# Laying out twice-used SBUF memory at round addresses in an eight-core spectral graph kernel

## The chip, the cores and the metric

The kernel runs on all 8 cores of one Trainium2 chip. Every core executes the same program on its own eighth of the output rows and never talks to the others. The time of a run is the device time of the slowest core in microseconds. One execution was also taken by the hardware profiler; its trace has times from the first instruction of a core (the span), and the page shown is that of the slowest core, core 0.

## The reference

Two layers on 4096 nodes with 128 features, both through the same 4096 x 4096 matrix `adj`:

```
h = relu(layernorm(x))
x = x + adj @ (exp(-evals * t)[:, None] * (adj.T @ h))      # spectral diffusion
h = relu(layernorm(x))
w = where(adj < 1, exp(-(1/adj - 1)**2 / 0.5), 0)
x = x + w @ (h @ W + B)                                     # message passing
```

All of it is float32. The matrix is 64 MB, and each core needs all of it twice: once in natural order for `adj.T @ h`, and once turned, for the product with the scaled spectrum.

## The kernel before

**Stages.** A core first forms the spectrum (SPECTRUM units): the strips of `adj` come as tiles of 128 x 1024 floats (512 KB, 4 KB in each partition), 128 of them, in four segments. Then it forms the diffusion (DIFFUSE units) chunk by chunk, 512 nodes at a time; chunk 0 is the core's own and is made from the `own` copy kept on the way, the other seven chunks read 112 tiles of the turned matrix. In between it makes the message weights out of `own` (the WEIGHT steps on VectorE and ScalarE), and the MESSAGE units multiply them with the normed rows `h2`. A column of ones at the end of each row of `h2` (129 columns a tile) gives the sum of the weights that the bias needs.

**One split unit.** For most units the float32 tile `raw` is split in two: ScalarE rounds it into `hi` (L683), VectorE subtracts, `lo = raw - hi` (L813), and TensorE makes six matmuls of 512 columns: twice the pair `hi` with the high and with the low part of the still operand (L903, L904), then two of `lo` with the high part (L909). The still operands are `node_hi`/`node_lo` in the SPECTRUM stage and `s_hi`/`s_lo` in the DIFFUSE stage. Some units are "whole": plain float32 matmuls straight from `raw` (L896).

**Order.** One list, UNITS, sets the order on every engine: ScalarE, VectorE and TensorE walk it, and SP issues the loads in the same order. `raw` is a ring of 10 slots; a load waits until the slot's last reader is done. After the last SPECTRUM unit (H_END) memory is given out a second time: `node_hi` and `node_lo` (16,384 bytes a partition each) are no longer read, and on top of them lie `h2`, two more slots of the raw ring (`more_raw`) and two more low-part slots (`more_lo`). All first uses of these wait for the end of H_END: the loads at L559, the low-part slots at L495, the ones of `h2` at L586; those lines are not touched by the diff. In the SPECTRUM stage the three low-part slots are `lo_slot` and the last 4 KB of `s_hi` and of `s_lo`, which are not filled yet.

**Addresses.** Tensors are given addresses one behind another, in the order of the statements; leaving the `with` of `node_hi` and `node_lo` gives their memory back. In bytes of a partition, by the sizes in the code: `raw` 0, `hi` 40,960, `own` 61,440, `x` 126,976, `node_hi` 143,360, `node_lo` 159,744 (to 176,128). All of these are multiples of 2,048. Then, over the nodes: `h2` 143,360 (32 x 129 x 4 = 16,512 bytes), `more_raw` 159,872, `more_lo` 168,064, `s_hi` 176,256, `s_lo` 191,616, `s_whole` 206,976, `lo_slot` 208,000, `work` 212,096, `rows` 220,288 and small ones behind it. Every address from `more_raw` on is 128 bytes past a multiple of 1,024.

Of the kernel before, what the change touches and what calls it, by code (L numbers as in the profile page):

```python
# [9 lines left out]
F32R = mybir.dt.float32r  # L10
# [10 lines left out]
P = 128  # L21
N = 4096
C = 128
TILES = N // P
# [8 lines left out]
UNIT = PIECES * BANK  # L33
# [7 lines left out]
LO = 3  # L41
# [102 lines left out]
MORE_RAW = 2  # L144
# [117 lines left out]
def build_program():  # L262
# [12 lines left out]
    def sb(name, shape, dtype=F32):  # L275
        return ctx.enter_context(nc.sbuf_tensor(name, shape, dtype))
# [11 lines left out]
            nc.sbuf_tensor("node_lo", [P, TILES, C], F32R) as node_lo:  # L288
        pass

    h2 = sb("h2", [P, TILES, C + 1])

    more_raw = sb("more_raw", [P, MORE_RAW, UNIT])

    more_lo = sb("more_lo", [P, LO - 1, UNIT], F32R)

    s_hi = sb("s_hi", [P, TILES - len(WHOLE_K), C], F32R)
    s_lo = sb("s_lo", [P, TILES - len(WHOLE_K), C], F32R)
# [684 lines left out]
```

How the kernel before makes its waits and increments, by code:

```python
    def wait_own(eng, g):  # L452
        strip = g * STRIPS // GROUPS
        last = max(n for n, u in enumerate(KEPT) if UNITS[u][3] == strip)
        by_dve = sum(n <= last for n in KEPT_BY_DVE)
        eng.wait_ge(dve_kept, by_dve)
        eng.wait_ge(act_kept, last + 1 - by_dve)
# [1 line left out]
    def wait_kept(eng, n):  # L460
        by_dve = sum(k <= n for k in KEPT_BY_DVE)
        if n in KEPT_BY_DVE:
            eng.wait_ge(dve_kept, by_dve)
        else:
            eng.wait_ge(act_kept, n + 1 - by_dve)
# [9 lines left out]
    def wait_source(eng, u):  # L476
        if UNITS[u][0] == MESSAGE:
            eng.wait_ge(weight_done, PARTS * UNITS[u][1] + UNITS[u][2] + 1)
        elif is_own(u):
            wait_own(eng, UNITS[u][2])
        else:
            eng.wait_ge(raw_here[RAW_SLOT[NTH_LOADED[u]]], 16 * RAW_USE[NTH_LOADED[u]])
# [1 line left out]
    def wait_hi_slot(eng, u):  # L487
        if NTH_SPLIT[u] >= HI:
            eng.wait_ge(unit_used, SPLIT[NTH_SPLIT[u] - HI] + 1)
# [4 lines left out]
    def wait_lo_slot(eng, u):  # L495
        if u in moved:
            eng.wait_ge(unit_used, H_END + 1)
        elif NTH_SPLIT[u] >= LO:
            eng.wait_ge(unit_used, SPLIT[NTH_SPLIT[u] - LO] + 1)
# [1 line left out]
    def wait_hi(eng, u):  # L503
        eng.wait_ge(hi_done, NTH_SPLIT[u] + 1)
# [1 line left out]
    def wait_lo(eng, u):  # L506
        eng.wait_ge(lo_done, NTH_SPLIT[u] + 1)
# [1 line left out]
    def wait_split(eng, u):  # L509
        if is_whole(u):
            eng.wait_ge(unit_used, u + 1)
        else:
            wait_lo(eng, u)
```

## Time and profile before

| what | value |
|---|---|
| three runs | 438.48, 438.65, 440.14 us; median 438.65 |
| the profiled execution: time of the slowest core | 442.23 us |
| its span on core 0 (slowest) | 440.7 us |
| spans of the eight cores | 436.3 to 440.7 us |
| TensorE busy (core 0) | 423.5 us, 96% of the span |
| VectorE busy | 357.4 us, 81% |
| ScalarE busy | 352.0 us, 80% |
| GpSimd busy | 0.9 us |
| moved by DMA | 128.84 MB, mean 292 GB/s |

The busy time of an engine is the time in which one of its instructions ran. TensorE's matmuls are pipelined, so a matmul's shown duration (about 0.4 us for 512 columns) overlaps the next one; the distance between two starts is what a matmul costs. A wait row names who waited, and what ended the wait.

### The profile page before, as it was taken

The page shows a single profiled execution, that of the slowest core. Times are in us where ns is not written, and L with a number is a line of the kernel's source. Part 1 is how long each engine was busy: PE and PEld are TensorE (multiplying, and loading weights), DVE is VectorE, ACT ScalarE, POOL GpSimd, SP SyncE. Part 2 cuts the span into 40 slices and gives each one's busy share as a digit, 9 for nine tenths or more (in the row PEclk, how much of TensorE's full clock was granted, in tenths as well). Part 3 has the DMA queues.
Part 4 walks back from the last instruction along what each step waited for, and adds up shares of the span by engine and source line. Part 5 has one row for each costly group of instructions (what it writes and reads, how often), then busy time and mean ns, then how long its engine had stood idle before and what let it go on. Part 6 is the DMA issues. An engine that isn't in the chain of part 4 may idle for free.

```text
span 440.7 us, 7495 instructions; the slowest of 8 cores (436.3 to 440.7 us)
## 1 busy us (share of the span) xinstructions
PE 423.5 (96%) x1938; PEld 327.2 (74%) x1938; DVE 357.4 (81%) x507; ACT 352.0 (80%) x442; POOL 0.9 (0%) x9
## 2 busy tenths in 40 slices
PE   1998999999999999999999999999999999999997
PEld 1544556778888887888886788677878888787796
DVE  1634746898899998999997999999897989979921
ACT  2564766779999997989999799998797988979721
POOL 0000000000000000000000000000000000000000
PEclk9999999999999999999999999999999999999999
DMA  7999999999999999999879969999999999998000
GB/s 218 314 327 343 324 326 331 343 318 329 297 289 335 344 317 277 302 323 349 308 263 297 316 228 319 348 326 337 327 331 336 342 311 332 314 319 307 1 1 26
DMA packets 36185, 128.84 MB, mean 292 GB/s; under 512 B 4272, under 2 KB 4784, under 8 KB 36144
## 3 DMA queue, kind: packets, MB, share of 16 engines
q1 hardware_dynamic: 36144, 128.35, 88.6%
q8 instruction: 18, 0.29, 0.3%
q14 instruction: 23, 0.19, 0.2%
HBM read 128.07 MB, written 0.26 MB: 291 GB/s over the span
## 4 chain that ended last, share of the span: by engine, by line
PE 82%; DMA 10%; DVE 3%; ACT 2%; issue 2%; DVEq 0%; ACTq 0%; SPq 0%
PE ps L909 22%; PE ps L904 21%; PE ps L903 21%; DMA raw<-adj_nat 9%; PE ps L896 7%; PE ps L879 6%; PE ps L924 3%; PE ps L836 1%; DMA x<-x_in 1%; ACT hi L683 1%; ACT own L610 1%; DVE s_lo L813 1%; DVE more_lo L813 1%; DVE own L801 0%; PE ps L951 0%
## 5 line engine op out<-in xcount | busy, mean ns | idle before, releaser
L683 ACT ACTIVATE hi<-raw 128x1024 fp32r<-128x1024 f32 x194 | 199.5, 1052 | 39.6 <-DMA raw<-adj_nat 20.5
L903 PE MATMUL ps<-hi,s_hi 128*128 128x512 f32 x240 | 98.5, 411 | 0.0
L904 PE MATMUL ps<-hi,s_lo 128*128 128x512 f32 x240 | 94.1, 392 | 0.0
L903 PE MATMUL ps<-hi,node_hi 128*128 128x512 f32 x214 | 87.9, 411 | 0.7 <-ACT hi L683 0.7
L813 DVE TENSOR_TENSOR lo_slot<-raw,hi 128x1024 fp32r<-128x1024 f32 x66 | 80.5, 1219 | 7.3 <-ACT hi L683 5.8
L904 PE MATMUL ps<-hi,node_lo 128*128 128x512 f32 x214 | 84.6, 395 | 0.0
L813 DVE TENSOR_TENSOR more_lo<-raw,hi 128x1024 fp32r<-128x1024 f32 x59 | 70.9, 1216 | 13.9 <-PE ps L909 12.2
L903 PEld LDWEIGHTS ps<-hi,s_hi 128*128 128x128 f32 x240 | 45.1, 188 | 11.4 <-issue 1.7
L904 PEld LDWEIGHTS ps<-hi,s_lo 128*128 128x128 f32 x240 | 45.1, 188 | 11.2 <-issue 1.7
L903 PEld LDWEIGHTS ps<-hi,node_hi 128*128 128x128 f32 x214 | 40.2, 188 | 13.8 <-issue 5.7
L813 DVE TENSOR_TENSOR s_hi<-raw,hi 128x1024 fp32r<-128x1024 f32 x34 | 41.5, 1222 | 9.9 <-ACT hi L683 8.5
L813 DVE TENSOR_TENSOR s_lo<-raw,hi 128x1024 fp32r<-128x1024 f32 x35 | 42.8, 1222 | 6.9 <-ACT hi L683 4.8
L904 PEld LDWEIGHTS ps<-hi,node_lo 128*128 128x128 f32 x214 | 40.2, 188 | 10.2 <-issue 1.4
L909 PE MATMUL ps<-more_lo,s_hi 128*128 128x512 f32 x146 | 46.0, 396 | 1.1 <-DVE more_lo L813 1.1
L896 PE MATMUL ps<-raw,own 128*128 128x512 f32 x84 | 40.2, 615 | 1.9 <-ACT own L610 1.4
L909 PEld LDWEIGHTS ps<-more_lo,s_hi 128*128 128x128 f32 x146 | 27.2, 188 | 8.3 <-issue 2.2
L879 PEld LDWEIGHTS ps<-h,own 128*128 128x128 f32 x256 | 29.4, 191 | 0.4
L879 PE MATMUL ps<-h,own 128*128 128x129 f32 x256 | 29.5, 275 | 0.0
L896 PEld LDWEIGHTS ps<-raw,own 128*128 128x128 f32 x84 | 16.0, 196 | 17.4 <-issue 16.6
L924 PE MATMUL ps<-ident,raw 128*128 128x128 f32 x128 | 17.5, 282 | 8.1 <-DMA raw<-adj_nat 8.1
L909 PE MATMUL ps<-lo_slot,node_hi 128*128 128x512 f32 x76 | 24.0, 397 | 1.0 <-DVE lo_slot L813 0.9
L909 PE MATMUL ps<-lo_slot,s_hi 128*128 128x512 f32 x76 | 24.1, 397 | 0.4 <-DVE lo_slot L813 0.4
(75 smaller groups left out, 482.7 us busy)
## 6 DMA issues: line engine op xcount, KB each, us to landing
raw<-adj_nat SPq DMA_DIRECT2D x128, 512.0 KB, 9.8
raw<-adj_t SPq DMA_DIRECT2D x94, 512.0 KB, 8.8
more_raw<-adj_t SPq DMA_DIRECT2D x18, 512.0 KB, 8.2
x<-x_in SPq DMA_DIRECT2D x3, 512.0 KB, 15.3
x<-x_in SPq DMA_DIRECT2D x2, 256.0 KB, 5.9
out<-x SPq DMA_DIRECT2D x2, 128.0 KB, 1.7
w_sb<-w_in SPq DMA_DIRECT2D x1, 64.0 KB, 5.5
b_sb<-b_in SPq DMA_DIRECT2D x1, 64.0 KB, 7.3
```

The costliest lines, as they stand in the source:

```text
L610: last = nc.scalar.activation(dst[:, i], src[:, i], func, bias=shift[:, p, i:i + 1], scale=rstd[:, p, i:i + 1])
L683: nc.scalar.activation(hi_of(u), source(u), ACT.Copy).then_inc(hi_done, 1)
L813: nc.vector.tensor_tensor(lo_of(u), source(u), hi_of(u).bitcast(F32), ALU.subtract).then_inc(lo_done, 1)
L836: last = nc.tensor.transpose(ps[:, dst, i * P:(i + 1) * P], src(i), ident[:, :])
L879: last = nc.tensor.matmul(ps[:, SUM_BANK + half * count + i, :C + 1], source(u)[:, tile_at:tile_at + P], h2[:, BLOCK * a + PIECES * b + k, :],
L896: last = nc.tensor.matmul(ps[:, bank, :], still, source(u)[:, i * BANK:(i + 1) * BANK], start=first, stop=stop)
L903: nc.tensor.matmul(ps[:, bank, :], still_hi[:, tile, :], moving, start=first, stop=False)
L904: nc.tensor.matmul(ps[:, bank, :], still_lo[:, tile, :], moving, start=False, stop=False)
L909: last = nc.tensor.matmul(ps[:, bank, :], still_hi[:, tile, :], lo[:, i * BANK:(i + 1) * BANK], start=False, stop=stop)
L924: last = nc.tensor.transpose(ps[:, keep_bank(n) + j // BLOCK, j % BLOCK * P:(j % BLOCK + 1) * P], raw_of(v)[:, j * P:(j + 1) * P], ident[: ...
```

## The change

`h2` is moved behind the two rings and given a memory of its own that is filled up to a multiple of 256 floats (1 KB), of which it uses the first 4,128 floats. `more_raw` and `more_lo` come first.

```
-    h2 = sb("h2", [P, TILES, C + 1])
-
     more_raw = sb("more_raw", [P, MORE_RAW, UNIT])
-
     more_lo = sb("more_lo", [P, LO - 1, UNIT], F32R)
+
+    h2_memory = sb("h2_memory", [P, -(-TILES * (C + 1) // 256) * 256])
+    h2 = h2_memory[:, :TILES * (C + 1)].rearrange("p (t c) -> p t c", c=C + 1)
```

By the sizes: `more_raw` 143,360, `more_lo` 151,552, `h2` 159,744 (17,408 bytes given out), `s_hi` 177,152, `s_lo` 192,512, `s_whole` 207,872, `lo_slot` 208,896, `work` 212,992, `rows` 221,184. All are multiples of 1,024, and `more_raw`, `more_lo`, `lo_slot` and `work` are multiples of 4,096 like `raw` and `hi`. Everything behind `h2` lies 896 bytes higher. No instruction, wait, loop or size of a tile changes.

## Rows read from the trace of the kernel before

**Rows 1.** Spans and granted clock of some cores.
```profile
core 0: 440.7 us, clock 1.000
core 2: 436.3 us, clock 1.000
core 5: 437.9 us, clock 1.000
```

**Rows 2.** The ones of `h2`, written when H_END ends: core 0, then core 2.
```profile
L586 POOL MEMSET h<- x1: 159/159/159, 236.9 to 236.9; 128x32 f32 x1
...
L586 POOL MEMSET h<- x1: 158/158/158, 232.5 to 232.5; 128x32 f32 x1
```

**Rows 3.** Busy time by stretch, core 0; columns named in the first line.
```profile
core 0: us, PE busy (x) PEld busy (x) DVE busy (x) ACT busy (x) POOL busy (x), PEclk, DMA share, GB/s
0.00:96.00 96.00, 83.40 (x291) 50.62 (x292) 55.36 (x138) 58.31 (x95) 0.77 (x8) 1.00 0.97 317
96.00:236.00 140.00, 140.00 (x658) 114.51 (x657) 127.82 (x118) 129.79 (x141) 0.00 (x0) 1.00 0.97 310
236.00:246.00 10.00, 9.06 (x43) 6.93 (x42) 9.16 (x10) 8.05 (x10) 0.16 (x1) 1.00 1.00 305
246.00:300.00 54.00, 53.41 (x229) 41.51 (x229) 53.68 (x74) 50.84 (x63) 0.00 (x0) 1.00 0.92 310
300.00:420.00 120.00, 120.00 (x577) 96.88 (x576) 106.65 (x152) 100.78 (x126) 0.00 (x0) 1.00 0.86 291
```

**Rows 4.** Who TensorE waited for: first 96 us, then the rest (core 0).
```profile
PE ps L924 <- DMA raw<-adj_nat: 8.1, 1, 8.1
...
PE ps L909 <- DVE more_lo L813: 1.1, 2, 0.6
PE ps L944 <- ACT rows L689: 0.4, 1, 0.4
PE ps L909 <- DVE lo_slot L813: 0.4, 1, 0.4
```

**Rows 5.** TensorE in time: a SPECTRUM unit, then a DIFFUSE unit (start, us).
```profile
100.83 0.39 PE L903 MATMUL ps<-hi,node_hi 128*128 128x512 f32 x1
...
101.75 0.62 PE L909 MATMUL ps<-s_lo,node_hi 128*128 128x512 f32 x2
102.21 0.39 PE L903 MATMUL ps<-hi,node_hi 128*128 128x512 f32 x1
...
320.85 0.39 PE L903 MATMUL ps<-hi,s_hi 128*128 128x512 f32 x1
...
321.77 0.63 PE L909 MATMUL ps<-more_lo,s_hi 128*128 128x512 f32 x2
322.23 0.60 PE L836 MATMUL ps<-ident,rows 128*128 128x128 f32 x4
```

**Rows 6.** Matmuls of split units by operands: busy us, mean ns; idle before.
```profile
L904 PE MATMUL ps<-hi,s_lo 128*128 128x512 f32 x240 | 94.1, 392 | 0.0
L904 PE MATMUL ps<-hi,node_lo 128*128 128x512 f32 x214 | 84.6, 395 | 0.0
L909 PE MATMUL ps<-more_lo,s_hi 128*128 128x512 f32 x146 | 46.0, 396 | 1.1 <-DVE more_lo L813 1.1
```

**Rows 7.** VectorE and ScalarE by operands: busy us, mean ns; idle before.
```profile
L813 DVE TENSOR_TENSOR more_lo<-raw,hi 128x1024 fp32r<-128x1024 f32 x59 | 70.9, 1216 | 13.9 <-PE ps L909 12.2 <-ACT hi L683 1.7
L813 DVE TENSOR_TENSOR more_lo<-more_raw,hi 128x1024 fp32r<-128x1024 f32 x12 | 14.5, 1218 | 0.0
L751 DVE TENSOR_TENSOR node_lo<-own,node_hi 128x512 fp32r<-128x512 f32 x8 | 5.5, 692 | 10.4 <-ACT node_hi L626 10.4
L773 DVE TENSOR_TENSOR s_lo<-work,s_hi 128x512 fp32r<-128x512 f32 x7 | 4.5, 684 | 0.0
L683 ACT ACTIVATE hi<-raw 128x1024 fp32r<-128x1024 f32 x194 | 199.5, 1052 | 39.6 <-DMA raw<-adj_nat 20.5 <-PE ps L909 18.6
L683 ACT ACTIVATE hi<-more_raw 128x1024 fp32r<-128x1024 f32 x18 | 18.6, 1050 | 4.1 <-PE ps L909 4.1
L626 ACT ACTIVATE node_hi<-own 128x512 fp32r<-128x512 f32 x8 | 5.0, 630 | 0.7
L652 ACT ACTIVATE s_hi<-work 128x512 fp32r<-128x512 f32 x7 | 4.1, 621 | 1.0 <-DVE work L762 1.0
```

**Rows 8.** Loads of the DIFFUSE stage: count, KB each, median us to landing.
```profile
raw<-adj_t SPq DMA_DIRECT2D x94, 512.0 KB, 8.8
more_raw<-adj_t SPq DMA_DIRECT2D x18, 512.0 KB, 8.2
```

**Rows 9.** The message matmul, whose moving operand is `h2` (named h): min/median/max ns.
```profile
L879 PE MATMUL ps<-h,own x256: 271/275/276, 306.1 to 435.5; 128*128 128x129 f32 x128
```

## The prediction, made before the result

> **What bounds the kernel now.** I read the spans of the cores first. They lie between 436.3 and 437.9 us except on core 0, which needs 440.7 us [rows 1]. Core 0 is already late when the SPECTRUM stage ends, at 236.9 us against 232.5 us on core 2 [rows 2], and keeps that. So the time of a run is set by the core that its first loads served worst, and this execution is such a case. Next comes busy time by stretch [rows 3]. In the first 96 us the DMA engines are busy 0.97 of the time and TensorE only 83.4 of 96 us: the opening waits for loads. From 96 to 236 us and from 300 to 420 us TensorE is busy in every microsecond. Between them, from 236 to 300 us, TensorE loses 0.94 + 0.59 = 1.5 us, and there VectorE is the tight one: 9.16 + 53.68 = 62.8 of 64 us. The granted clock is full, 1.00, in each stretch. Last come TensorE's own waits [rows 4]. There is one of 8.1 us for the first load, at the very start; after 96 us there are 1.1 + 0.4 us for VectorE's low parts, 0.4 us at the very end, and none for a load. The reader is to see that only three things could move the end: the pace of TensorE's matmuls, the arrival of the loads of the opening, and the length of VectorE's instructions between 236 and 300 us.
>
> **The change part by part.** It adds and removes no instruction and no wait. What it moves is addresses, so its price is how much faster or slower the same instructions run when the memory behind the nodes starts at a multiple of 1 KB instead of 128 bytes past one. The trace helps, for the kernel before uses both kinds: `raw`, `hi`, `own` and the nodes are round, everything from `more_raw` on is 128 bytes off.
>
> *The opening.* `raw`, `x` and `own` stay where they are. Only the low-part slots move, and in the opening VectorE, busy 55.36 of 96 us, writes them beside a TensorE that waits for loads [rows 3]. Price 0, hidden by the loads; without that cover it is the VectorE price below.
>
> *TensorE, moving operand.* In a SPECTRUM unit the four matmuls that read the round `hi` start from 100.83 to 101.75 us, 0.230 us each, and the two that read the off slot in `s_lo` take 102.21 - 101.75 = 0.46 us, also 0.230 us each. In a DIFFUSE unit the same two sums, 321.77 - 320.85 over four and 322.23 - 321.77 over two, are 0.230 and 0.230 us [rows 5]. Off and round cost the same at this resolution. The mean durations allow a little more: 396 ns for the matmuls on `more_lo` against 392 ns for those on `hi` with `s_lo` [rows 6]. Were those 4 ns the offset's doing, the (240 + 214) / 2 = 227 split units with two such matmuls each would save 454 x 4 ns = 1.8 us. That is the lower bound. I take 0, because the starts are what counts and show none of it.
>
> *TensorE, still operand.* `node_lo` is round and its matmuls take 395 ns; `s_lo` is off and takes 392 ns [rows 6]. The sign is against a gain. If round still operands cost 3 ns more, the 240 matmuls of the DIFFUSE stage on `s_lo` lose 0.7 us. The unit as a whole, 102.21 - 100.83 = 1.38 us with the round nodes and 322.23 - 320.85 = 1.38 us with the off spectrum, says 0 [rows 5]. I take 0.
>
> *VectorE and ScalarE.* The subtraction takes 1216 ns from `raw` (round) and 1218 ns from `more_raw` (off), both into an off slot; ScalarE's rounding takes 1052 ns from `raw` and 1050 ns from `more_raw` [rows 7]. So the address of one input does not matter. An instruction with all operands round is L751, 692 ns for 512 columns; one with all operands off by 128 bytes is L773, 684 ns. On ScalarE L626 (round) takes 630 ns and L652 (off) 621 ns [rows 7]. These differ in more than address (L751 and L626 run in the opening, under other loads), but as a bound they are the nearest rows: round operands could cost 8 or 9 ns an instruction. Off the stretch from 236 to 300 us this is covered: 118 instructions of VectorE from 96 to 236 us would add 1.1 us to an engine with 12.2 us free, 152 from 300 to 420 us would add 1.4 us where 13.3 us are free. ScalarE has 5.1 us free of 64 between 236 and 300 us, where 73 instructions at 9 ns are 0.7 us [rows 3]. On the path are VectorE's 10 + 74 = 84 instructions between 236 and 300 us: at most 84 x 9 ns = 0.8 us later [rows 3]. The other end is that the two waits for low parts vanish, 1.5 us [rows 4]. I take 0, as the rows with a single moved operand are much nearer to the 1024-column work than the 512-column ones.
>
> The Trainium skill, in "SBUF — State Buffer" under "Who interferes with whom", has it that only the port pair shared by VectorE and GpSimd makes engines stand in each other's way. By that rule two addresses cannot collide and the 8 ns have another cause, so the loss would be 0 and not 0.8 us; the trace has no case that parts the two.
>
> The same page, under "Door 1: The DMA port swizzle", says that what counts for an access is whether it stays within a line of 16 bytes. Both 128 bytes and 1 KB are multiples of 16, so by that rule the rounding gives nothing and the 1.8 us of the lower bound would be 0 too; the equal starts in [rows 5] agree, 0.230 us against 0.230 us.
>
> *Loads.* The 18 loads into `more_raw` land after 8.2 us, the 94 into the round ring after 8.8 us [rows 8]. The off address shows no cost; and TensorE waits for no load after 96 us [rows 4]. Price 0, hidden by the ring's lead. The two slots come free by the same unit as before, since every first use of the second memory waits for the end of H_END, whichever node lies below. If the lead were gone, a saving of the size between these medians, 0.6 us a load, would be felt 18 times; the sign speaks against it.
>
> *`h2`.* It starts at a multiple of 4 KB before and after, with the same 129 columns a tile. Its matmul, 275 ns [rows 9], and the writes into it keep their addresses modulo 4 KB. Price 0. The ones are written at the same release.
>
> **The sum.** 0 + 0 + 0 + 0 + 0 = 0 us, with bounds of -1.8 - 1.5 = -3.3 us and +0.7 + 0.8 = +1.5 us. The profiled execution took 442.23 us, 1.5 us beyond its span of 440.7 us [rows 1], and by the sum stays there. It lies 3.6 us above the median of the runs, since core 0 left the SPECTRUM stage 4.4 us after core 2 [rows 2]; a core of 436.3 to 437.9 us with the same 1.5 us gives 437.8 to 439.4 us, which is where the median of 438.65 us lies. I predict 438.6 us.
>
> **The rivals.** (a) *The offset costs every engine a little, and the change takes it back.* TensorE then gains up to 1.8 us and the waits for low parts go, another 1.5 us: 435.4 us at the full price. For it: 396 against 392 ns in [rows 6], and that VectorE is tight exactly where TensorE waits. Against it: `node_lo` at 395 ns has the opposite sign, and the starts in [rows 5] are equal. It leaves the band of 0.5% (2.2 us, about what a measurement of this kernel can tell from no change) only if both parts come nearly whole.
>
> (b) *Round operands collide.* With the change `raw`, `hi` and the low-part slot of a subtraction nearly all start at the same place modulo 4 KB, as the operands of L751 do among themselves. VectorE gets longer and pushes TensorE between 236 and 300 us. At 9 ns an instruction this is 439.4 us, no more than within the band. It decides from 2.2 us / 84 = 26 ns an instruction on, 2% of 1216 ns, and then gives 440.8 us and more. For it: 692 against 684 ns and 630 against 621 ns. Against it: the price wanted is three times what these rows show, and ScalarE's rounding from `raw` to `hi`, both round, is 2 ns from that with one operand off.
>
> (c) *The addresses are not what the sizes say.* The trace shows none. If the allocation already rounds to something coarser, or puts tensors in another order, the change does nothing of note: 438.65 us. This cannot be told from my forecast by the time.
>
> **How the numbers follow.** No effect that can be measured, with (c) in it: 0.66. A loss by (b) within the band: 0.08; beyond it: 0.08. A gain by (a) within the band: 0.06; beyond it: 0.12. I give (a) more than (b) beyond the band because two places could pay for it and its bound of 3.3 us passes 2.2 us, while the bound of the loss, 1.5 us, does not. So faster 0.12, same 0.66 + 0.08 + 0.06 = 0.80, slower 0.08. The range leaves out the 0.20 beyond the band on either side: 438.65 less and plus 2.2 us, 436.4 to 440.9 us. It holds the highest of the three runs, 440.14 us.
>
> **What would show it right or wrong.** Right: after 96 us the split units still take 1.38 us, the L909 matmuls on `more_lo` stay at 395 to 397 ns, the subtraction at 1215 to 1222 ns, the `more_raw` loads land after 8 to 9 us, and TensorE's idle time between 236 and 300 us stays near 1.5 us. Wrong towards (a): L909 falls to 392 ns or the starts of its pair lie closer than 0.46 us, and the waits for low parts vanish. Wrong towards (b): L813 is over 1240 ns where all operands are round, and TensorE's waits between 236 and 300 us grow. What would make the prediction wrong without either is a change of the opening, whose loads the addresses do not touch: the 4.4 us by which core 0 was late there, beside core 2, were its alone in size, and another draw of such a delay moves the slowest core.

## The result and the profile after

The changed kernel takes 435.78 us (median of six runs, 435.01 to 437.04) against 439.12 us for the kernel before in the same six rounds: ratio 0.9914, 95% interval 0.9899 to 0.993. It is 3.3 us faster. The forecast was 438.6 us, 436.4 to 440.9 us, most likely unchanged.

Spans and granted clock of three cores of the changed kernel, against [rows 1]; core 3 is its slowest.
```profile
core 0: 433.4 us, clock 1.000
core 2: 431.4 us, clock 1.000
core 3: 433.8 us, clock 1.000
```
Every core gained, not only the slowest. The median of the eight spans falls from 436.55 to 432.4 us.

Busy time by stretch, core 3 of the changed kernel, columns as in [rows 3].
```profile
0.00:96.00 96.00, 85.24 (x307) 53.30 (x308) 57.33 (x140) 59.40 (x97) 0.77 (x8) 1.00 0.96 313
96.00:232.00 136.00, 136.00 (x646) 112.75 (x645) 125.64 (x117) 129.21 (x140) 0.16 (x1) 1.00 0.98 323
232.00:242.00 10.00, 9.03 (x44) 6.92 (x43) 10.00 (x11) 8.43 (x11) 0.00 (x0) 1.00 1.00 326
242.00:296.00 54.00, 53.22 (x228) 41.17 (x227) 53.68 (x76) 50.92 (x63) 0.00 (x0) 1.00 0.92 304
296.00:416.00 120.00, 120.00 (x596) 98.88 (x595) 105.45 (x150) 100.10 (x125) 0.00 (x0) 1.00 0.87 290
```
The share of TensorE that is busy tells nothing here: from 96 to 232 and from 296 to 416 us it is full, as before. Nor does the count. From 296 to 416 us TensorE runs 596 matmuls, against 577 in the stretch of the same length in [rows 3], but 144 of them, against 128, are the short ones of the MESSAGE units, since this stretch ends at a later place in the list; those of split units are 414 against 413. What tells is the distance between starts, further down. From 232 to 296 us TensorE is idle for 0.97 + 0.78 = 1.75 us, where it was 1.5 us from 236 to 300 us.

What TensorE waited for after 96 us, core 3 of the changed kernel, against [rows 4].
```profile
PE ps L909 <- DVE more_lo L813: 1.2, 2, 0.7
...
PE ps L909 <- DVE lo_slot L813: 0.4, 1, 0.4
```
The waits for low parts did not go; they are 1.6 us where they were 1.5 us.

TensorE in time: a SPECTRUM unit on core 3 and a DIFFUSE unit on core 2 of the changed kernel (start, us), against [rows 5].
```profile
105.41 0.39 PE L903 MATMUL ps<-hi,node_hi 128*128 128x512 f32 x1
...
106.31 0.62 PE L909 MATMUL ps<-s_hi,node_hi 128*128 128x512 f32 x2
106.77 0.39 PE L903 MATMUL ps<-hi,node_hi 128*128 128x512 f32 x1
...
333.70 0.39 PE L903 MATMUL ps<-hi,s_hi 128*128 128x512 f32 x1
...
334.61 0.62 PE L909 MATMUL ps<-lo_slot,s_hi 128*128 128x512 f32 x2
335.06 0.39 PE L903 MATMUL ps<-hi,s_hi 128*128 128x512 f32 x1
```
From the start of a unit to the start of the next it is 106.77 - 105.41 = 1.36 us and 335.06 - 333.70 = 1.36 us, where it was 1.38 us in [rows 5]. Rows are given to 0.01 us, so one unit says little. Over all units of all eight cores that run without a stall (some 530 to 560 of each kind) the mean of this distance, over six matmuls, is

| ns from matmul to matmul | before | after |
|---|---|---|
| SPECTRUM units | 231.3 | 227.1 |
| DIFFUSE units | 231.9 | 227.6 |

That is 25 ns a SPECTRUM unit and 26 ns a DIFFUSE unit. (Where a stall is taken to begin moves these means by some 0.3 ns, and the gain of a unit by 1 or 2 ns.) For 107 and 120 units it is 2.7 + 3.1 = 5.8 us, more than the whole gain; where the rest went is the last experiment.

Groups of the changed kernel (core 3): matmuls, the subtraction and two more of VectorE, against [rows 6] and [rows 7], then loads, against [rows 8].
```profile
L904 PE MATMUL ps<-hi,s_lo 128*128 128x512 f32 x240 | 93.7, 390 | 0.0
L904 PE MATMUL ps<-hi,node_lo 128*128 128x512 f32 x214 | 83.5, 390 | 0.0
L909 PE MATMUL ps<-more_lo,s_hi 128*128 128x512 f32 x146 | 45.4, 392 | 1.4 <-DVE more_lo L813 1.2
...
L813 DVE TENSOR_TENSOR more_lo<-raw,hi 128x1024 fp32r<-128x1024 f32 x59 | 70.9, 1216 | 12.6 <-PE ps L909 11.0 <-ACT hi L683 1.6
...
L751 DVE TENSOR_TENSOR node_lo<-own,node_hi 128x512 fp32r<-128x512 f32 x8 | 5.5, 692 | 10.5 <-ACT node_hi L626 10.5
...
L773 DVE TENSOR_TENSOR s_lo<-work,s_hi 128x512 fp32r<-128x512 f32 x7 | 4.5, 682 | 0.0
...
raw<-adj_t SPq DMA_DIRECT2D x94, 512.0 KB, 8.7
more_raw<-adj_t SPq DMA_DIRECT2D x18, 512.0 KB, 8.9
```
All matmuls of split units got shorter, the ones on `hi` with `node_lo` too (395 to 390 ns), and none of these two operands moved. The L909 matmuls on `more_lo` fell from 396 to 392 ns, which the prediction had named as a sign towards (a). VectorE's 1216 ns is the same to the nanosecond. The `more_raw` loads land after 8.9 us here and 8.2 us in [rows 8], which is the spread between cores: the medians of the eight cores run from 6.8 to 9.3 us before and from 7.1 to 9.5 us after.

One fact could not be read from the trace: the addresses. The program's table of tensors, which no view of the profile shows, has `raw` not at 0 but at 384 bytes, behind 256 bytes of scratch and four constants. So `raw`, `hi`, `own` and the nodes stand at 384 modulo 1,024. What was called off in the prediction stood at 512 modulo 1,024, and in the changed kernel it stands at 384 like the rest. By that table the change made nothing round; it gave all operands the same place. The experiments rest on the distances between tensors, which follow from the sizes, and not on where the first one stands.

### The profile page after: what moved, and what is told of

It is laid out like the page before. It is cut to its first block, busy times and chain, and to the rows that moved or that the text cites. A ratio compares the mean times of both kernels' runs of the same rounds, so it can differ in the third digit from the quotient of the medians.

```text
span 433.8 us, 7495 instructions; the slowest of 8 cores (431.4 to 433.8 us)
## 1 busy us (share of the span) xinstructions
PE 418.2 (96%) x1938; PEld 327.1 (75%) x1938; DVE 356.8 (82%) x507; ACT 351.6 (81%) x442; POOL 0.9 (0%) x9
## 4 chain that ended last, share of the span: by engine, by line
PE 84%; DMA 7%; DVE 4%; ACT 2%; issue 2%; DVEq 0%; ACTq 0%; SPq 0%
PE ps L909 22%; PE ps L903 21%; PE ps L904 21%; PE ps L896 8%; PE ps L879 7%; DMA raw<-adj_nat 6%; PE ps L924 3%; PE ps L836 1%; DMA x<-x_in 1%; ACT own L610 1%; DVE lo_slot L813 1%; ACT hi L683 1%; DVE more_lo L813 1%; DVE own L801 0%; DVE bn L705 0%
## 5 line engine op out<-in xcount | busy, mean ns | idle before, releaser
L904 PE MATMUL ps<-hi,s_lo 128*128 128x512 f32 x240 | 93.7, 390 | 0.0
L904 PE MATMUL ps<-hi,node_lo 128*128 128x512 f32 x214 | 83.5, 390 | 0.0
L813 DVE TENSOR_TENSOR more_lo<-raw,hi 128x1024 fp32r<-128x1024 f32 x59 | 70.9, 1216 | 12.6 <-PE ps L909 11.0
L904 PEld LDWEIGHTS ps<-hi,s_lo 128*128 128x128 f32 x240 | 45.1, 188 | 10.4 <-issue 1.7
L904 PEld LDWEIGHTS ps<-hi,node_lo 128*128 128x128 f32 x214 | 40.2, 188 | 9.7 <-issue 2.2
L909 PE MATMUL ps<-more_lo,s_hi 128*128 128x512 f32 x146 | 45.4, 392 | 1.4 <-DVE more_lo L813 1.2
L909 PEld LDWEIGHTS ps<-more_lo,s_hi 128*128 128x128 f32 x146 | 27.1, 188 | 8.6 <-issue 2.9
L879 PEld LDWEIGHTS ps<-h_memory,own 128*128 128x128 f32 x256 | 29.4, 191 | 0.4
L879 PE MATMUL ps<-h_memory,own 128*128 128x129 f32 x256 | 29.5, 275 | 0.0
L924 PEld LDWEIGHTS ps<-ident,raw 128*128 128x128 f32 x128 | 15.7, 146 | 11.7 <-issue 10.1
L909 PE MATMUL ps<-lo_slot,node_hi 128*128 128x512 f32 x76 | 23.7, 393 | 0.7 <-DVE lo_slot L813 0.7
```

The lines of the kernel that those rows point to most:

```text
L813: nc.vector.tensor_tensor(lo_of(u), source(u), hi_of(u).bitcast(F32), ALU.subtract).then_inc(lo_done, 1)
L879: last = nc.tensor.matmul(ps[:, SUM_BANK + half * count + i, :C + 1], source(u)[:, tile_at:tile_at + P], h2[:, BLOCK * a + PIECES * b + k, :],
L904: nc.tensor.matmul(ps[:, bank, :], still_lo[:, tile, :], moving, start=False, stop=False)
L909: last = nc.tensor.matmul(ps[:, bank, :], still_hi[:, tile, :], lo[:, i * BANK:(i + 1) * BANK], start=False, stop=stop)
L924: last = nc.tensor.transpose(ps[:, keep_bank(n) + j // BLOCK, j % BLOCK * P:(j % BLOCK + 1) * P], raw_of(v)[:, j * P:(j + 1) * P], ident[: ...
```

## The experiments

**TensorE with one group of operands displaced.** Two theories were left after the traces. A: TensorE pays by itself when its operands stand at different places. B: the writes of VectorE or ScalarE collide with TensorE's reads when they stand at different places. The kernel runs 26 copies of the split unit in each of twelve groups and leaves out everything else.

```
...
for i in range(2):
    moving = slot(hi, u, 0, 5)[:, i * BANK:(i + 1) * BANK]
    nc.tensor.matmul(ps[:, i, :], still_hi, moving, start=True, stop=False)
    nc.tensor.matmul(ps[:, i, :], still_lo, moving, start=False, stop=False)
for i in range(2):
    last = nc.tensor.matmul(ps[:, i, :], still_hi, slot(lo, u, l, 3)[:, i * BANK:(i + 1) * BANK],
                            start=False, stop=True)
```


> The whole computation is left out (the output is only a copy of the core's rows of x). TensorE runs 26 split units of six matmuls in each of twelve groups, alone (groups 1 to 4), beside VectorE's subtraction (5 to 8), beside ScalarE's rounding (9, 10) and beside both (11, 12). Offsets of 128 bytes against the moving hi are given to the low part (2), the still operands (3), both (4), VectorE's output (6), output and low part (7), VectorE's second input (8), ScalarE's output (10), and still operands, low part and VectorE's output together (12, as in the kernel before). Theory A, TensorE itself pays when its operands do not lie at the same place modulo 1 KB: groups 1, 5, 9, 11 go at 227 ns a matmul, groups 2 to 4 at 230 to 233 ns, and VectorE's address changes nothing. Theory B, collision of engines: groups 1 to 4 all go at one pace, and groups 6, 7 (and 10, 12) are 3 to 5 ns a matmul slower than 5 (9, 11).

The pairs on the low part in time, core 2: one a unit, ten units between the two rows of each group. In order: nothing displaced; low part 128 bytes higher; still operands 128 higher; both 128 higher; nothing of TensorE's, but VectorE's output 128 higher.
```profile
40.23 0.62 PE L148 MATMUL ps<-lo,w_hi 128*128 128x512 f32 x2
...
53.83 0.62 PE L148 MATMUL ps<-lo,w_hi 128*128 128x512 f32 x2
...
76.38 0.62 PE L148 MATMUL ps<-lo,w_hi 128*128 128x512 f32 x2
...
90.18 0.62 PE L148 MATMUL ps<-lo,w_hi 128*128 128x512 f32 x2
...
113.00 0.63 PE L148 MATMUL ps<-lo,w_hi 128*128 128x512 f32 x2
...
126.94 0.62 PE L148 MATMUL ps<-lo,w_hi 128*128 128x512 f32 x2
...
149.86 0.63 PE L148 MATMUL ps<-lo,w_hi 128*128 128x512 f32 x2
...
163.77 0.63 PE L148 MATMUL ps<-lo,w_hi 128*128 128x512 f32 x2
...
220.98 0.62 PE L148 MATMUL ps<-lo,w_hi 128*128 128x512 f32 x2
...
234.58 0.62 PE L148 MATMUL ps<-lo,w_hi 128*128 128x512 f32 x2
```
Ten units take 13.60, 13.80, 13.94, 13.91 and 13.60 us. Over the eight cores, in ns a matmul: 226.7 with nothing displaced, 230.8 with the low part, 232.4 with the still operands, 231.9 with both. Beside VectorE and ScalarE, in place or displaced, it is 226.7 in every group in which TensorE's own operands agree (5, 6, 8 to 11). Theory A holds and B falls. Groups 7 and 12 repeat groups 2 and 4 beside VectorE and beside both engines, and take 230.8 and 231.8 ns. Group 4 is the DIFFUSE stage of the kernel before, 231.9 ns in both. The SPECTRUM stage before, with only the low part displaced, had 231.3 ns and group 2 has 230.8.

The Trainium skill, in "SBUF — State Buffer" under "Who interferes with whom", names only the port pair of VectorE and GpSimd as a place where engines meet, and says that TensorE waits on no other engine. Groups 5, 6 and 8 to 11 agree: 226.7 ns with VectorE, ScalarE or both running, as without them.

**Everything 128 bytes higher.** If the place itself counts, and not the distance, moving all tensors alike must cost.
```
+    lead = sb("lead", [P, 32])
     raw = sb("raw", [P, RAW, UNIT])
```


> The changed kernel with every tensor 128 bytes higher, so that the mutual places stay as in the changed kernel and all of them stand at 512 modulo 1 KB, where the kernel before had only what lies behind the nodes. If mutual places count: ratio to the kernel before 0.991 (0.989 to 0.993), as the changed kernel, and 227 to 228 ns from matmul to matmul. If the absolute place counts (512 modulo 1 KB is bad in itself): no gain or a loss, 1.000 to 1.008, since now hi, raw and the nodes stand there too.

Ratio 0.9922 (0.9898 to 0.9946), 227.3 and 227.5 ns a matmul in the two stages. Core 2, six DIFFUSE units apart:
```profile
333.89 0.62 PE L910 MATMUL ps<-more_lo,s_hi 128*128 128x512 f32 x2
...
342.05 0.62 PE L910 MATMUL ps<-more_lo,s_hi 128*128 128x512 f32 x2
```
8.16 us / 6 = 1.360 us, as in the changed kernel. All tensors now stand where, modulo 1 KB, only the moved ones stood in the kernel before. Distance counts; of place, none of the two tried costs anything.

**Low-part slots alone, and the spectrum alone, displaced in the changed kernel.**
```
+    gap = sb("gap", [P, 32])
     more_lo = sb("more_lo", [P, LO - 1, UNIT], F32R)
...
-    h2_memory = sb("h2_memory", [P, -(-TILES * (C + 1) // 256) * 256])
+    h2_memory = sb("h2_memory", [P, -(-TILES * (C + 1) // 256) * 256 - 32])
...
+    gap_before = sb("gap_before", [P, 32])
     lo_slot = sb("lo_slot", [P, UNIT], F32R)
+    gap_behind = sb("gap_behind", [P, 224])
```


> The changed kernel with only more_lo and lo_slot (and h2) 128 bytes higher than the others modulo 1 KB. If the low part's place is the cause (read by TensorE or written by VectorE): the DIFFUSE stage goes back to 231 to 232 ns a matmul, the SPECTRUM stage, with one of three slots off, a third of the way, ratio 0.994 to 0.998. If the still operands of the DIFFUSE stage are the cause: ratio 0.991, paces as in the changed kernel.

Ratio 0.9964 (0.9942 to 0.9986). DIFFUSE 230.2 ns, SPECTRUM 228.3 ns: as expected in the SPECTRUM stage, a little less than expected in the DIFFUSE stage, where group 2 of the measurement has 230.8.
```
+    gap_before = sb("gap_before", [P, 32])
     s_hi = sb("s_hi", [P, TILES - len(WHOLE_K), C], F32R)
...
+    gap_behind = sb("gap_behind", [P, 224])
     lo_slot = sb("lo_slot", [P, UNIT], F32R)
```


> The changed kernel with only s_hi, s_lo and s_whole 128 bytes higher modulo 1 KB. They are the still operands of the DIFFUSE stage, and their last 4 KB are two of three low-part slots of the SPECTRUM stage. If the low part's place is the cause: the SPECTRUM stage goes two thirds back to 231 ns, the DIFFUSE stage stays at 228 ns, ratio 0.994 to 0.997. If the still operands are the cause: the DIFFUSE stage goes back to 231 ns and the SPECTRUM stage stays at 228 ns, about the same ratio, but with the stages exchanged.

Ratio 0.9997 (0.9974 to 1.002): the whole gain is gone. DIFFUSE 232.5 ns, SPECTRUM 229.7 ns. Neither alternative held alone. The still operands cost in the DIFFUSE stage (group 3: 232.4), and as low-part slots the same memory costs two thirds of the loss in the SPECTRUM stage. The DIFFUSE stage of this kernel, core 2, seven units apart:
```profile
333.31 0.62 PE L911 MATMUL ps<-lo_slot,s_hi 128*128 128x512 f32 x2
...
343.07 0.62 PE L911 MATMUL ps<-more_lo,s_hi 128*128 128x512 f32 x2
```
9.76 us / 7 = 1.394 us: displaced still operands with the low part in place are even slower than the kernel before, where both were displaced together (231.9 ns).

**Which distances cost.** The unit of the first measurement again, TensorE alone, with the offsets as a list.

> The whole computation is left out; TensorE alone runs 26 split units of six matmuls in each of 23 groups, and in each group some operands lie a number of bytes higher. Groups 2 to 12: both still operands 4, 16, 32, 64, 128, 192, 256, 320, 384, 448, 512 higher. 13 to 18: the low part 16, 64, 192, 256, 384, 448 higher. 19: the high still operand alone 128; 20: the low still operand alone 128; 21: everything 128; 22: the high still operand alone 256; 1 and 23: nothing. Theory A (mutual place): groups 1, 21 and 23 take 226.7 ns a matmul, group 6 takes 232.4 ns as in the first measurement, and there is a period at which the cost vanishes: 512 bytes if it goes by still rows (group 12 at 226.7 and 9 not), 256 bytes if groups 9, 16 and 22 are at 226.7 too. Theory A': the cost is graded by the distance, so 4 to 64 bytes cost less than 128 and 256 costs most. Rival, absolute place: group 21 is slower than group 1.

Ten units each, core 2: still operands 128 bytes higher, 256 higher, and all operands 128 higher.
```profile
214.69 0.64 PE L114 MATMUL ps<-lo,w_hi 128*128 128x512 f32 x2
...
228.63 0.62 PE L114 MATMUL ps<-lo,w_hi 128*128 128x512 f32 x2
...
280.65 0.62 PE L114 MATMUL ps<-lo,w_hi 128*128 128x512 f32 x2
...
294.25 0.62 PE L114 MATMUL ps<-lo,w_hi 128*128 128x512 f32 x2
...
755.18 0.61 PE L114 MATMUL ps<-lo,w_hi 128*128 128x512 f32 x2
...
768.78 0.61 PE L114 MATMUL ps<-lo,w_hi 128*128 128x512 f32 x2
```
13.94, 13.60 and 13.60 us. In ns a matmul, means over the eight cores (208 and more, but for 256, from the next measurement):

| still operands higher by, bytes | 0 | 4 | 16 | 32 | 64 | 128 | 192 | 208 | 224 | 240 | 252 | 256 |
|---|---|---|---|---|---|---|---|---|---|---|---|---|
| ns | 226.7 | 232.4 | 233.3 | 233.3 | 233.3 | 232.4 | 228.9 | 231.9 | 233.3 | 228.1 | 230.0 | 226.7 |

At 320, 384, 448 and 512 bytes it is 233.3, 232.4, 228.9 and 226.7 ns, as at 64, 128, 192 and 0. For the low part alone it is 231.1, 230.4, 231.1 and 226.7 ns at 16, 64, 192 and 256. In all the distances tried the period is 256 bytes. The cost is not graded: 4 bytes cost as much as 128. Nor does the distance alone set it. At 252 bytes no core took the 230.0 ns of the table: cores 0 to 3 took 233.3 ns and cores 4 to 7 took 226.7 ns, as with no distance at all. At 240 bytes core 3 took 226.7 ns and the others 228.3 ns; with the low part 64 higher cores 0 and 6 took 231.7 ns and the others 230.0 ns. At 4 bytes all eight took 232.4 ns. The high or the low still operand alone 128 higher costs 232.2 and 231.1 ns.

The Trainium skill, in "SBUF — State Buffer" under "Door 1: The DMA port swizzle", has it that an access pays for crossing from one line of 16 bytes to the next. By that rule a distance of 16 or 128 bytes, both whole lines, would cost nothing; the measurement has 233.3 and 232.4 against 226.7 ns, and it decides.

**Finer distances and other matmuls.**

> The whole computation is left out; TensorE alone, 13 groups. 2 to 5: both still operands 208, 224, 240, 252 bytes higher than hi and low part, against a period of 256. 6: still operands and low part both 192 higher, as in the second kernel of this call. 7 to 10: the message matmul (256 plain float32 matmuls of 129 columns), with rows 516, 512 and 1024 bytes apart, and with the still operand 128 higher. 11, 12: plain float32 matmuls of 512 columns, still operand in place and 128 higher. Theory A (cost by distance modulo 256 bytes): 2 to 5 lie between 228.9 ns, which 192 bytes cost, and 226.7 ns, falling or flat; group 6 is between 228 and 229 ns. Rival: there is a distance that is better than none, below 226.7 ns. For plain float32 no theory has a number from rows but the 430 ns a matmul of the whole units, which was the same in both kernels: 11 and 12 equal at 430 ns; 7 to 10 within 3 ns of the 111.6 ns of the trace if that matmul waits for its still operand, and a few ns apart otherwise.

The distances from 208 to 252 are in the table; they neither fall nor stay flat, so that expectation missed. No distance beat none, on any core. Group 6, still operands and low part 192 higher together, took 231.7 ns, more than the 228 to 229 expected. Groups 7 to 10 and 11, core 2 (start, length, count of passes):
```profile
231.78 57.41 PE L114 MATMUL ps<-hi,lo 128*128 128x129 f32 x512 [0.34 <-DVE mark L87]
289.54 57.41 PE L114 MATMUL ps<-hi,lo 128*128 128x129 f32 x512 [0.34 <-DVE mark L87]
347.29 57.41 PE L114 MATMUL ps<-hi,lo 128*128 128x129 f32 x512 [0.34 <-DVE mark L87]
405.05 57.41 PE L114 MATMUL ps<-hi,lo 128*128 128x129 f32 x512 [0.34 <-DVE mark L87]
462.80 55.17 PE L118 MATMUL ps<-hi,w_hi 128*128 128x512 f32 x128 [0.34 <-DVE mark L87]
```
The message matmul takes 57.41 us in all four layouts, and group 12 starts 55.52 us after group 11 and takes 55.51 us to the group behind it. Plain float32 matmuls do not feel the distances tried: moving rows 516, 512 and 1,024 bytes apart, and the still operand 128 bytes higher. The place of `h2`, with its rows of 516 bytes, is free.

**The smallest edit: 128 bytes of padding in the kernel before, and 64.**
```
-    h2 = sb("h2", [P, TILES, C + 1])
+    h2_memory = sb("h2_memory", [P, TILES * (C + 1) + 32])
+    h2 = h2_memory[:, :TILES * (C + 1)].rearrange("p (t c) -> p t c", c=C + 1)
```


> The kernel before, order and all, with 128 bytes of padding behind h2 and nothing else, which brings all that follows to the same place modulo 256 bytes as hi and raw (but to another place modulo 512 and 1024). If the distance modulo 256 is all: ratio 0.991 (0.988 to 0.994), SPECTRUM and DIFFUSE units at 227 to 228 ns a matmul, as in the changed kernel. If the order of the tensors, or the multiple of 512 or 1024, has a part in it: 0.994 to 1.000.

Ratio 0.9919 (0.9892 to 0.9946), 227.4 and 227.7 ns a matmul. Core 2, seven DIFFUSE units apart:
```profile
334.44 0.62 PE L910 MATMUL ps<-lo_slot,s_hi 128*128 128x512 f32 x2
...
343.96 0.62 PE L910 MATMUL ps<-more_lo,s_hi 128*128 128x512 f32 x2
```
9.52 us / 7 = 1.360 us. The order of the tensors and the multiple of 1 KB have no part in the gain. The other edit has 16 in place of 32:

> The kernel before with 64 bytes of padding behind h2: low part and spectrum stand 192 bytes from hi modulo 256. By the sweep (192 bytes cost 228.9 ns for still operands, 231.1 for the low part alone, nothing measured for both): 228 to 230 ns a matmul in the DIFFUSE stage and 231 in the SPECTRUM stage, where the low part alone is displaced; ratio 0.994 to 0.998. If only being in place counts, and any displacement costs the same: 1.000.

Ratio 0.9996 (0.9975 to 1.0017), 231.7 ns in the DIFFUSE stage and 231.4 in the SPECTRUM stage. The expected partial gain did not come: with still operands and low part displaced together 192 bytes cost what 128 cost, as group 6 of the measurement beside it says.

**Where the rest of the gain went.** The time from the ones of `h2` to the end of the span is the DIFFUSE stage and what follows. By [rows 2] and the spans it was 440.7 - 236.9 = 203.8 us on core 0 and 436.3 - 232.5 = 203.8 us on core 2. Here are, on core 2, the ones of `h2` and the turning of the second chunk's sums (L836), some 59 us later, for the kernel before and then the changed one:
```profile
232.46 0.16 POOL L586 MEMSET h<- 128x32 f32 x1 [230.65 <-PE ps L909]
...
291.25 0.60 PE L836 MATMUL ps<-ident,rows 128*128 128x128 f32 x4
...
229.30 0.16 POOL L586 MEMSET h_memory<- 128x32 f32 x1 [227.49 <-PE ps L909]
...
288.04 0.60 PE L836 MATMUL ps<-ident,rows 128*128 128x128 f32 x4
```
58.79 us became 58.74 us: next to nothing, in the stretch in which VectorE is busy 59.2 of 60 us before and 59.4 after. Yet 36 split units lie in it, which at 26 ns each are worth 0.9 us. One pair of matmuls on a low part shows how this is lost, core 2 of the kernel before and then of the changed one:
```profile
278.10 0.70 PE L909 MATMUL ps<-more_lo,s_hi 128*128 128x512 f32 x2 [0.59 <-DVE more_lo L813]
...
274.94 0.70 PE L909 MATMUL ps<-more_lo,s_hi 128*128 128x512 f32 x2 [0.65 <-DVE more_lo L813]
```
It starts 278.10 - 232.46 = 45.64 and 274.94 - 229.30 = 45.64 us after the ones. TensorE gets there earlier and waits longer, as VectorE writes the low part no sooner. From L836 to the end it is 436.3 - 291.25 = 145.1 and 431.4 - 288.04 = 143.4 us; the 1.7 us that the stage gained are all there. So one more kernel moves some of VectorE's work for the weights out of that stretch:
```
-WEIGHT_SPACE = 12
+WEIGHT_SPACE = 11
+LATER = 20
...
-        u = max(OWN_AT[g] + 4, start + WEIGHT_SPACE)
+        u = max(OWN_AT[g] + 4, start + (12 if start < H_END else WEIGHT_SPACE))
+        if u > H_END:
+            u = max(u, H_END + LATER)
```


> The changed kernel with the weight steps of group 7 and later begun 20 units after H_END instead of 11 and then 11 units apart instead of 12, so that VectorE has less to do in the first 60 us of the DIFFUSE stage, where it is busy without a break and where the changed kernel gained only 0.07 us (T marks on core 2: 59.54 before, 59.47 after). If the gain of 26 ns a split unit is held back there by VectorE: the time from the ones of h2 to the end of the span falls from 202.1 us by 0.5 to 1.2 us, ratio to the kernel before 0.988 to 0.991. If it is not VectorE that holds it: 202.1 us and a ratio of 0.991, as the changed kernel.

> The changed kernel once more, on the chip of the run beside it: ratio to the kernel before 0.9914 (0.989 to 0.994), 202.1 us from the ones of h2 to the end of the span on every core.

The changed kernel again: 437.09 us, ratio 0.9921 (0.9896 to 0.9947), and 202.1 us from the ones to the end on all eight cores. With later weights: 435.19 us, ratio 0.9897 (0.9866 to 0.9928), and 201.0 us on all eight cores. Core 2 of that kernel: ones, the same pair on the low part (now L912), and L836 (now L839):
```profile
231.75 0.16 POOL L589 MEMSET h_memory<- 128x32 f32 x1 [229.93 <-PE ps L912]
...
276.00 0.62 PE L912 MATMUL ps<-more_lo,s_hi 128*128 128x512 f32 x2
...
289.23 0.60 PE L839 MATMUL ps<-ident,rows 128*128 128x128 f32 x4
```
The pair starts 276.00 - 231.75 = 44.25 us after the ones, without a wait. 57.48 us in place of 58.74: 1.26 us come back there, 0.2 us of it is lost later, and the stage is 1.1 us shorter. The intervals of the two whole times overlap; the stage lengths of the eight cores do not. So VectorE did hold the gain back. But 1.26 us is more than the 0.9 us held back: the wait of 0.59 us, which the kernel before had as well, is gone too. Later weights in the kernel before were not run, so how the 1.1 us divide is not shown. This kernel has the lowest ratio of those run here.

## Why the prediction was wrong

**What bounds the kernel** held. TensorE's pace sets all but the opening and the stretch behind H_END, and both of these showed in the gain: of the 5.8 us that the units are worth, the median span gained 4.15 us. The ones of `h2` came 2.4 us earlier on the median core (230.3 us in place of 232.7), where the units ahead of them are worth 3.0 us; an estimate from these two is that the opening hid 0.6 us behind its loads. In the first 59 us behind the ones VectorE held back 0.9 us. The time of the slowest core, 3.3 us shorter, has its own chance with the first loads in it besides.

**TensorE, moving operand** is the step that failed, and the still operand with it. I compared, inside the kernel before, the four matmuls that read the round `hi` with the two that read an off slot, found 0.230 us for both [rows 5], and took the price of the offset as 0. The measurement with TensorE alone shows why this comparison is empty. A displaced low part slows the unit from 13.60 to 13.80 us in ten, and the matmuls on `hi` slow down with those on `lo`. Every split unit of the kernel before had a displaced operand, the SPECTRUM units their low part and the DIFFUSE units low part and still operands, so there was no clean unit in that trace to compare with. The equal 1.38 us of the two kinds was an equal cost, not an absent one. Besides, the rows are given to 0.01 us and the effect is 0.025 us a unit: over single units it cannot be seen, over ten it can. The term that I set at 0, with -1.8 us as its bound, is 25 and 26 ns for 227 units, 5.8 us. The bound was too small because it charged 4 ns to the two matmuls on the low part alone, and all six of a unit pay.

**The still operand**: 395 ns with `node_lo` against 392 with `s_lo` [rows 6] was taken as a sign against a gain. Both were slow; in place they take 390 ns.

**Round and off** was wrong as a description, by the program's table. I took the first tensor to be at 0. The moved tensors stood at multiples of 512 and became unround. It did no harm to the sum, as only the distance counts, but it would have misled anyone who wanted to repeat the gain: with all tensors at multiples of 512 the gain is the same.

**VectorE and ScalarE, loads, `h2`**: price 0, and so it was. The subtraction stays at 1216 ns, TensorE still waits for no load after 96 us, the message matmul takes the same in every layout. The 8 ns by which L751 was longer than L773 [rows 7] are not the work of the place: in the changed kernel all their operands stand at the same place modulo 256 bytes, and they still differ, 692 against 682 ns.

**The rivals.** (a) came within 0.4 us of the time, 435.4 against 435.78 us, but by luck. The offset does cost, yet TensorE alone pays, three times what (a) gave it; and the waits for low parts, from which (a) had 1.5 us, are still there at 1.6 us. That VectorE and the opening kept back some of the 5.8 us brought the total near the 3.3 us of (a). (b) fell: with all operands at one place nothing collides. (c) was true only in that the first tensor does not stand at 0, by the program's table, and that did not matter; the distances followed the sizes, as the gain with 128 bytes of padding and none with 64 show.

**What is open**: why TensorE pays for a distance modulo 256 bytes, why some distances (192, 240) cost less than others, and why the same program at 240 and 252 bytes pays on some cores and not, or less, on others. The weight loads of L904 take 188 ns in both kernels, so the price is not in their length. The runs show the period and the prices, not the cause. Whether other row lengths or other kinds of matmul have another period was not tried. The slowest core still varies with its first loads: in the two profiled executions before and after it stands 1.4 us (433.8 against 432.4 us, the changed kernel) to 4.2 us (440.7 against 436.55 us, before) above the median core.

## What to carry to other kernels

Give the moving operand, both still operands and the low part of a split float32 matmul like this one the same address modulo 256 bytes; a pad of 128 bytes behind one odd tensor (here `h2` with its 129 columns) was worth 0.8% of this kernel. When you want to know whether a layout costs, compare whole periods over tens of units, and make sure that one of the two has nothing of what you suspect; the cost need not show on the instruction whose operand is displaced. And when the bound engine gets faster, look for the stretch in which another engine was level with it: there the gain is held back until that engine is relieved.

## What the runs showed of the hardware

A split unit of six matmuls of 512 columns takes 1.360 us with operands in place, at a granted clock of 1.00, and up to 1.400 us (233.3 ns a matmul) displaced; 4 bytes are enough. At 252 bytes the same program pays the whole price on cores 0 to 3 and none on cores 4 to 7. The effect is TensorE's own: subtraction on VectorE and rounding on ScalarE beside it change nothing. Plain float32 matmuls, of 129 or 512 columns, show none of it at the distances tried.
